# A Swin block on one NeuronCore: the divide and the copy of the centred residual move ahead of a maximum, the first values take another PSUM bank, and the last variance moves ahead of an output product

### What does this kernel compute?

```python
h = _ln(xw, ln1_g, ln1_b)
qkv = h @ qkv_w.T + qkv_b
attn = jnp.einsum('whnd,whmd->whnm', q * hd ** (-0.5), k)
attn = jax.nn.softmax(attn + bias[None], axis=-1)
o = jnp.einsum('whnm,whmd->whnd', attn, v)
xw = xw + o @ proj_w.T + proj_b
h = _ln(xw, ln2_g, ln2_b)
h = jax.nn.gelu(h @ fc1_w.T + fc1_b, approximate=False)
xw = xw + h @ fc2_w.T + fc2_b
```

### What was edited?

Three edits, all in the order of work or in a bank's number; no instruction is added or taken away.

- DVE, in each step c: `divide(c, 0)` and `keep2(c - 1)` come ahead of the maximum of unit g = 3 of half 1. The add of that unit stays ahead of both.
- The values of chunk 0 go to bank 4 (T_PS[0]) and no longer to bank 0. The first score waits for `log1` (bank 0 was read by the first logarithm), and no longer for the copied values; the first turn into banks 4 and 5 waits for these.
- PE, in the tail: `down(1)` comes after `variance2(7)` and no longer ahead of it.

```diff
--- before.py
+++ after.py
@@ -313,7 +313,7 @@
 
                     dst = v_blk[r, f % 2, :, 16:48].rearrange("p w (k e) -> p w k e", e=16)
                     dst = dst[:, :, ::-1, HD * hh:HD * (hh + 1)]
-                    src = S_PS[1 if f else 0][r].rearrange("p (w k d) -> p w k d", k=2, d=HD)
+                    src = (S_PS[1] if f else T_PS[0])[r].rearrange("p (w k d) -> p w k d", k=2, d=HD)
                     ins = act.activation(dst, src, ACT.Copy)
                 ins.then_inc(v_copied, 1)
 
@@ -562,12 +562,14 @@
                 if there(p):
                     residual(p)
                 if there(c):
-                    for g in range(2, G):
-                        add_bias(c, 1, g)
-                        find_max(c, 1, g)
+                    add_bias(c, 1, 2)
+                    find_max(c, 1, 2)
+                    add_bias(c, 1, 3)
                     divide(c, 0)
                 if there(p):
                     keep2(p)
+                if there(c):
+                    find_max(c, 1, 3)
                 if p == NCH - 1:
                     square2_last()
                 if c == -1:
@@ -666,11 +668,9 @@
             def make_v(f):
                 if f >= 1:
                     pe.wait_ge(biased, unit_of(f, 0, 1) + 1)
-                else:
-                    pe.wait_ge(log1, 1)
                 for w in range(NW):
                     for hh in range(2):
-                        ins = pe.matmul(S_PS[1 if f else 0][NT * hh:NT * (hh + 1), NT * w:NT * (w + 1)], h1[:, f % 2, w, :],
+                        ins = pe.matmul((S_PS[1] if f else T_PS[0])[NT * hh:NT * (hh + 1), NT * w:NT * (w + 1)], h1[:, f % 2, w, :],
                                         wv[:, hh, :, :].rearrange("p k d -> p (k d)"), start=True, stop=True,
                                         tile_position=(0, NT * hh))
                 ins.then_inc(v_ready, 1)
@@ -683,7 +683,7 @@
                         pe.wait_ge(k_scaled, c)
                         pe.wait_ge(divided, 2 * (c - 1) + 1)
                     else:
-                        pe.wait_ge(v_copied, 1)
+                        pe.wait_ge(log1, 1)
                 else:
                     pe.wait_ge(v_copied, c + 1)
                     if there(c + 1):
@@ -708,6 +708,8 @@
                     pe.wait_ge(shifted, n + 1)
                     if n >= 2:
                         pe.wait_ge(expd, n - 1)
+                    else:
+                        pe.wait_ge(v_copied, 1)
                     for pr in range(2):
                         for hp in range(2):
                             i = 2 * pr + hp
@@ -857,10 +859,10 @@
                     center2(p)
                 if p == NCH - 1:
                     down(0, y_bank(0), slice(0, TC))
-                    down(1, y_bank(1), slice(0, TC))
                 if there(c):
                     turn(c, 2)
 
+            down(1, y_bank(1), slice(0, TC))
             for c in range(2, NCH - 1):
                 up(c + 1)
                 down(c, y_bank(c), slice(0, TC))
```

### What did one profiled run look like?

The page is one execution under the profiler, slowest core; times in us unless marked ns, Lnnn a source line. Parts: engine busy times, 40 slices in busy tenths (PEclk is TensorE's granted clock), DMA queues, the critical chain, the costliest instruction groups (busy, mean ns, idle before and its releaser), DMA issues.

```text
span 172.8 us, 6347 instructions
## 1 busy us (share of the span) xinstructions
PE 154.2 (89%) x2688; PEld 86.3 (50%) x2688; DVE 121.2 (70%) x222; ACT 126.6 (73%) x177; POOL 91.3 (53%) x103
## 2 busy tenths in 40 slices
PE   7978699999999999999999999999999968876972
PEld 7535355664565557546645655575476533111210
DVE  4556995969796977879597969778796923351332
ACT  4444968668696889778786968897786369759990
POOL 7500659537585858485675858584857622002000
PEclk9999999999999999999999999999999999999999
DMA  3760000000000000000000000000000000013133
GB/s 76 210 227 0 4 2 4 4 0 4 2 8 0 4 0 4 6 6 0 4 4 0 4 4 2 4 4 4 0 6 0 4 0 4 0 61 121 64 121 121
DMA packets 3245, 4.71 MB, mean 27 GB/s; under 512 B 946, under 2 KB 1298, under 8 KB 3218
## 3 DMA queue, kind: packets, MB, share of 16 engines
q1 hardware_dynamic: 2840, 4.23, 7.1%
q0 software_dynamic: 256, 0.07, 0.4%
q10 hardware_dynamic: 122, 0.01, 0.1%
HBM read 2.21 MB, written 2.10 MB: 25 GB/s over the span
## 4 chain that ended last, share of the span: by engine, by line
PE 54%; ACT 26%; DVE 10%; issue 7%; ACTq 1%; DVEq 0%
PE ps L714 13%; ACT pt L264 11%; PE ps L624 9%; PE ps L698 7%; PE ps L732 6%; PE ps L739 5%; DVE s_sb L493 4%; ACT v_blk L317 4%; PE ps L630 3%; ACT hid L353 3%; PE ps L606 2%; PE ps L791 2%; ACT rstd L277 2%; ACT rstd L343 2%; PE ps L673 2%
## 5 line engine op out<-in xcount | busy, mean ns | idle before, releaser
L219 POOL TENSOR_TENSOR s_sb<-s_sb,mx 128x512 f32<-128x512 f32 x64 | 66.2, 1044 | 46.0 <-DVE mx L503 46.0
L493 DVE TENSOR_TENSOR s_sb<-ps,bias_t 128x512 f32<-128x512 f32 x64 | 43.7, 683 | 11.9 <-PE ps L698 11.9
L503 DVE TENSOR_REDUCE mx<-s_sb 128x8 f32<-128x512 f32 x64 | 43.9, 686 | 2.2
L264 ACT ACTIVATE pt<-ps 128x1024 f32<-128x1024 f32 x32 | 32.6, 1020 | 12.4 <-PE ps L714 12.3
L714 PEld LDWEIGHTS ps<-ident,s_sb 128*128 128x128 f32 x256 | 27.4, 140 | 22.5 <-issue 19.9
L714 PE MATMUL ps<-ident,s_sb 128*128 128x128 f32 x256 | 35.2, 279 | 2.1 <-ACT pt L264 1.4
L698 PE MATMUL ps<-k_m,q_sb 32*64 32x256 f32 x512 | 18.1, 386 | 2.4 <-DVE att L523 1.4
L732 PEld LDWEIGHTS ps<-pt,v_blk 128*32 128x32 f32 x1024 | 15.0, 110 | 9.8 <-ACT pt L264 9.3
L732 PE MATMUL ps<-pt,v_blk 128*32 128x64 f32 x1024 | 17.6, 220 | 1.5 <-ACT pt L264 0.6
L225 POOL TENSOR_TENSOR h_sb<-h_sb,rstd 128x512 f32<-128x512 f32 x8 | 10.2, 1278 | 16.1 <-ACT rstd L343 16.1
L353 ACT ACTIVATE hid<-ps,fb 128x1024 f32<-128x1024 f32 (+2 forms) x16 | 16.8, 1112 | 1.6 <-PE ps L777 1.5
(11 more groups left out here) (94 smaller groups left out, 179.5 us busy)
## 6 DMA issues: line engine op xcount, KB each, us to landing
x_sb<-in_x_dram SPq DMA_DIRECT2D x8, 256.0 KB, 4.9
out_dram<-y_sb SPq DMA_DIRECT2D x7, 256.0 KB, 2.0
out_dram<-y_sb SPq DMA_DIRECT2D x2, 128.0 KB, 1.8
raw_b<-in_L_conv_rpb_dram POOLq DMA_DIRECT2D x8, 8.0 KB, 2.8
f_nat<-in_L_conv_fc_w_dram SPq DMA_DIRECT2D x2, 16.0 KB
w_nat<-in_L_conv_qkv_w_dram ACTq DMA_DIRECT2D x1, 12.0 KB
p_nat<-in_L_conv_proj_w_dram SPq DMA_DIRECT2D x1, 4.0 KB
vec_r<-in_L_conv_ln_g_dram ACTq DMA_DIRECT2D x1, 0.1 KB
```

What stands on the lines that cost most here:

```text
L219: pool.tensor_tensor(tile, tile, mx[:, n % 4, :].unsqueeze(2).to_broadcast([128, 2 * NH, NT]), ALU.subtract).then_inc(shifted, 1)
L264: act.activation(pt[:, n % 8:n % 8 + 2, :, :, :].rearrange("p u a k n -> p (u a k n)"), ps[:, 4:6, :].rearrange("p u n -> p (u n)"), ACT.E ...
L493: dve.tensor_tensor(s_sb[:, n % NSB, :, :, :].rearrange("p a h m -> p a (h m)"), S_PS[g].rearrange("p (a k) -> p a k", a=2), bias_t[:, :, ...
L503: dve.reduce_max(mx[:, n % 4, :], s_sb[:, n % NSB, :, :, :].rearrange("p a h m -> p (a h) m"), AX.X)\
```

### How long did it take before?

| what | us |
|---|---|
| median of 3 runs | 175.2 |
| lowest and highest | 173.99, 179.06 |
| the profiled execution, whole time | 174.56 |
| its span | 172.8 |
| busy in the span: PE, ACT, DVE, POOL | 154.2, 126.6, 121.2, 91.3 |

### What was expected?

It took two circles meeting at the score, DVE's last by a little, as the bound. 2.96 + 0.64 + 1.39 = 4.99 us, counted as 4.8, from 174.56 gave 169.8 us, range 168.5 to 172.3.

### Did it help?

Faster: a run takes 3.0% less time than it did.

The changed kernel takes 169.11 us (median of 4 runs, 168.8 to 169.82), the kernel before 174.66 (median of 4). The ratio is 0.970, with an interval from 0.965 to 0.975: 3% less, where 169.8 us and "faster" were forecast. The ratio leaves out the slow execution of the kernel before, 179.06 us, and so is not the quotient of the two medians. The profiled execution took 168.93 us with a span of 167.2, against 174.56 and 172.8.

What follows compares the result with a forecast made beforehand.

Steps and rivals of the forecast that it cites:

- Two circles: Steady step: one chain over DVE, one over PE and ACT, meeting at the score, where DVE's comes last by a little.
- The sum of the DVE edit: Divide and copy ahead of the last maximum: 1.74 at six scores, 0.57 behind them, 0.65 in the last step, 2.96 us.
- 0.29 a step to the divide: At the score: of the divide's 0.65 us, 0.29 comes in before PE's own turn binds; six times, 1.74 us.
- 0.10 to the copy: Behind the score: the variance's wait for ACT's square goes, 0.10 us in each of four steps, 0.17 in chunk 2.
- First values: Chunk 0: the first score no longer waits for ACT's copy of v and starts 0.64 us sooner, at 14.70.
- Tail: The last variance ahead of down(1) starts 1.66 us sooner; later stalls leave a gain of 1.39 us.
- The new wait for add_y(2): Tail: up(4) waits for add_y(2), so ACT stalls 0.47 us ahead of gelu(4).
- The discount at the end: From the summed gain of 4.99 us, 4.8 counted, for latencies read to about 0.05 and a near second circle.
- Rival 1: At the score, q and not the divide releases it; 1.74 us is lost, 171.5 us; chance 0.08.
- Rival 2: Tail: ACT isn't ready behind its table load, the logarithm starts 1.1 us later; 170.7 us; chance 0.07.
- Rival 3: The maximum held behind divide and copy delays POOL's subtraction and the turn; 179.5 us without cover, about 176 half; chance 0.04.
- Rival 4: Steady step: the second circle halves the gain; 171.3 us; chance 0.15.

Runs made afterwards that it cites:

- The repeat: The changed kernel run once more, beside the kernel with the output product of chunk 2 in bank 7: 169.45 us, ratio 0.971 against the kernel before.

### Why was the prediction right, and where it was off?

**What bounds the kernel.** Two circles, closed at the score, DVE's last by a little. That held. In the changed kernel the score starts 1.02 after its turn, and DVE's 0.61 (the divide starts 0.04 after the turn's start, where it was 0.65; 0.65 forecast) brought in 0.30 there: the gain was the distance to the second circle and not what DVE saved. That the divide is what released the score in the kernel before is shown from the other side by the kernel with the copy ahead of the divide: the divide ends 1.19 after the turn's start and not 0.46, and the score follows it by the same 0.25.

**The sum of the DVE edit.** 2.96 forecast, 3.00 in the traces (2.40 + 0.60). But a step of the working was wrong under it: the terms were booked to the wrong instructions. I gave 0.29 a step to the divide and 0.10 to the copy, as two waits of their own. They are one behind the other on PE. With the copy back in its place the divide alone is worth nothing in the steady step, since a score that starts 0.29 sooner makes the variance wait for the square by that much longer. And with the copy ahead and the divide late the step is 15.87: the copy alone is worth nothing there either. The sum was right only because both were moved; for an edit of one of them my terms would have given 0.29 or 0.10 a step, and the runs show none.

**First values.** 0.64 forecast, 0.72 from the masked keys to the score. The hand-over from DVE to PE was 0.10, I had 0.15 to 0.2.

**Tail.** 1.66 and the loss of 0.27 behind it; measured 1.75 and 0.29. The new wait for add_y(2) is where the prediction put it, 0.40 for 0.47. The hand-over from the square to the variance was 0.06, I had taken 0.15; the 0.15 from add_y(2) to up(4) was as taken.

**The discount at the end** was off too. From 4.99 I went to 4.8 for "latencies read to about 0.05", and the hand-overs turned out shorter than I took them, not longer. The full sum gives 169.6 us, and with the 0.42 at the start, of which no step of mine spoke, 169.15, for a profiled 168.93. That 0.42 is scatter of the start, so it would be luck to hit it. The repeat, against the kernel before on its own chip, gave 174.42 - 169.45 = 4.97, the undiscounted sum.

**Rivals.** Rival 1 (q releases the score) fell: the step shortened, and moving the divide moves the score. It is close, though: q ends 0.22 before the score starts, and q and the turn aren't told apart here. Rival 2 (ACT isn't ready behind its table load) fell: the load that began at 148.01 ended at 149.29, and the logarithm ran at 149.45. The drain of 1.38 us that the Trainium skill, "ScalarE: Activation LUTs", section "What ACT_TABLE_LOAD costs", adds to a load is not seen here: between the end of the load and the next instruction lie 0.16 us, and these end with PE's variance; between the end of the gelu ahead of the load (145.87 + 2.12) and the load lie 0.02. Rival 3 (the held maximum) fell for this change, but the mechanism exists: with two spare maxima it costs 0.48 a step, and the whole is 3.8 us longer than with one. Its price of 1.0 a step, for no cover at all, wasn't tested. Rival 4 (half the steady gain; its price of 1.5 halves the last step's 0.65 too) fell with the step of 15.44.

### What carries over to other kernels?

When two chains meet at one instruction, moving the work of the later one forward is worth only the distance to the other, so look up what comes last next and stop there. And look at the instruction queued behind the one that is freed: if it waits for the same engine's next result, both must move or the gain is lost one place later. The work that is put back pays nothing as long as its own reader is late; adding one and then two copies of it brackets that cover directly.

### What did the runs show of the hardware?

PE's granted clock can fall in the tail, where PE works about two thirds of the time (9.34 us of the last 14 in the kernel before): in one execution of the kernel with the first values alone it was granted 0.50 from 160 to 162 us and 1.00 again from 165, and this cost 1.65 us, more than the edit had won. In the stretch of 3 us ahead of it PE had been busy for 1.61 us. The changed kernel shows a lower clock only after its last gelu (0.83 from 163 to 167 us), where little work is left for PE. I had worked with one clock for the whole span.

The time from the end of one engine's instruction to the start of PE's that waits for it differs from pair to pair: 0.06 us from DVE's square to the variance (the changed kernel), 0.09 to 0.10 from the masked keys to the first score (the runs with the values moved), 0.15 from add_y(2) to up(4) (the changed kernel), 0.25 from the divide to the score (the copy ahead of the divide), and 0.15 from ACT's square to the variance (the copy put back). Why they differ was not looked into. For differences of a few tenths each kind has to be read from its own row.
